# Sixty-eight rows of a short last tile moved into free places of six full feed-forward steps

**Profile.** One profiled execution on the slowest core, in us unless ns is written; L12 is line 12 of the kernel. 1 busy time (PEld: TensorE's weight loads), 2 busy tenths in 40 slices (PEclk: granted clock), 3 DMA queues, 4 the chain that ended last, 5 costly groups with the idle time before them and its releaser, 6 DMA issues.

```text
span 419.7 us, 9980 instructions
## 1 busy us (share of the span) xinstructions
PE 407.2 (97%) x3721; PEld 341.7 (81%) x3721; DVE 325.4 (78%) x884; ACT 259.4 (62%) x504; POOL 179.9 (43%) x261
## 2 busy tenths in 40 slices
PE   6999899999999999989999999999999999999996
PEld 5989899999999999864777766678766876886786
DVE  0477699889798978746799988999999888773652
ACT  1134545466556664579766886678988879265561
POOL 2256434355666465660065535455335442630100
PEclk9899999999999999999999999999999999999999
DMA  7898898777978964314785763224555463203102
GB/s 214 265 234 236 224 220 217 184 176 189 215 182 205 193 178 105 64 39 116 197 227 133 244 198 105 91 67 77 77 92 148 139 133 77 72 6 75 48 21 73
DMA packets 83986, 60.38 MB, mean 144 GB/s; under 512 B 67491, under 2 KB 73484, under 8 KB 83939
## 3 DMA queue, kind: packets, MB, share of 16 engines
q1 hardware_dynamic: 83939, 59.76, 57.5%
HBM read 35.57 MB, written 7.94 MB: 104 GB/s over the span
## 4 chain that ended last, share of the span: by engine, by line
PE 76%; DVE 8%; POOL 5%; ACT 4%; issue 3%; DMA 2%; SPq 1%; DVEq 0%; ACTq 0%; POOLq 0%
PE bank L592 12%; PE bank L820 8%; PE bank L822 8%; PE bank L821 8%; PE bank L796 5%; PE bank L800 5%; PE bank L797 5%; PE bank L799 5%; PE bank L798 5%; PE bank L893 2%; PE bank L650 2%; PE bank L653 2%; DVE x L1334 2%; DMA xa_sb<-in_xa 1%; POOL v L1162 1%
## 5 line engine op out<-in xcount | busy, mean ns | idle before, releaser
L1488 DVE SCALAR_TENSOR_TENSOR glo<-g,up,ghi 128x512 f16<-128x512 f32 (+2 forms) x108 | 81.8, 777 | 31.8 <-ACT ghi L1026 31.6
L820 PE MATMUL bank<-w2hi,ghi 128*128 128x192 f16 (+2 forms) x414 | 101.9, 246 | 0.4 <-ACT ghi L1026 0.4
L821 PE MATMUL bank<-w2lo,ghi 128*128 128x192 f16 (+2 forms) x414 | 101.8, 246 | 0.0
L822 PE MATMUL bank<-w2hi,glo 128*128 128x192 f16 (+2 forms) x414 | 101.8, 246 | 0.0
L1017 ACT ACTIVATE g<-bank,b_sb,down 128x512 f32<-128x512 f32 (+2 forms) x108 | 81.3, 763 | 32.2 <-PE bank L800 28.4
L1026 ACT ACTIVATE ghi<-g,up 128x512 f16<-128x512 f32 (+2 forms) x108 | 76.1, 709 | 0.0
L592 PE MATMUL bank<-wtok_sb,xa_sb 128*128 128x192 f32 x384 | 69.8, 332 | 1.9 <-DMA xa_sb<-in_xa 1.9
L592 PEld LDWEIGHTS bank<-wtok_sb,xa_sb 128*128 128x128 f32 x384 | 62.2, 191 | 2.2 <-DMA xa_sb<-in_xa 2.1
L1162 POOL TENSOR_TENSOR v<-x,v 128x384 f16<-128x384 f32 x32 | 27.6, 863 | 65.8 <-ACT v L962 65.8
L962 ACT CAST v<-x 128x384 f16<-128x384 f32 x32 | 16.4, 513 | 60.1 <-DVE x L1334 60.1
L1177 POOL TENSOR_TENSOR v<-x,v 128x512 f16<-128x512 f32 (+2 forms) x18 | 21.9, 1216 | 53.6 <-ACT v L989 53.3
(11 more groups left out here) (215 smaller groups left out, 945.9 us busy)
## 6 DMA issues: line engine op xcount, KB each, us to landing
xa_sb<-in_xa SPq DMA_DIRECT2D x32, 384.0 KB, 3.7
xb_sb<-in_xb SPq DMA_DIRECT2D x16, 384.0 KB, 4.5
out_ab<-h SPq DMA_DIRECT2D x15, 384.0 KB
wmax<-in_ain SPq DMA_DIRECT2D x5, 768.0 KB, 6.9
aout_sb<-in_aout SPq DMA_DIRECT2D x5, 576.0 KB, 5.5
raw<-in_ain SPq DMA_DIRECT2D x3, 768.0 KB, 5.2
wst<-in_ain SPq DMA_DIRECT2D x2, 768.0 KB, 5.5
h<-in_txtb SPq DMA_DIRECT2D x16, 90.0 KB, 4.0
```

The costliest lines, as they stand in the source:

```text
L820: eng.matmul(out, hi, w2hi[:, q, :], start=(q == 0), stop=False)
L821: eng.matmul(out, hi, w2lo[:, q, :], start=False, stop=False)
L822: mm = eng.matmul(out, lo, w2hi[:, q, :], start=False, stop=(q == KH - 1))
L1488: eng.scalar_tensor_tensor(glo[:, s % 2, q, 0:N], g32[:, u % 4, 0:N], up[:, 3:4], ghi[:, s % 2, q, 0:N], ALU.mult, ALU.subtract).then_inc( ...
```

**Starting point.**

| what | value |
|---|---|
| median of three runs | 421.98 us |
| the profiled execution | 421.48 us, span 419.7 us |
| TensorE (PE) busy | 407.2 us, 97% |
| VectorE (DVE) busy | 325.4 us, 78% |
| ScalarE (ACT) busy | 259.4 us, 62% |
| GpSimd (POOL) busy | 179.9 us, 43% |
| granted TensorE clock, mean | 0.996 |
| share of TensorE in the chain that ended last | 76% |

**Task.**

```python
h = concatenate([tok(x, W, b), txt], axis=1)       # 32 x 273 x 192
h = h + attn(layernorm(h))
# in the feed-forward part:
cls_tokens, patch_tokens = x[:, :6], x[:, 6:]
patch_out = gelu(patch_tokens @ fc1_w.T + fc1_b) @ fc2_w.T + fc2_b
...
h = h + concatenate([cls_out, patch_out], axis=1)
```

**Patch.** The 68 rows of the fifth tile of `hc` are, once attention has been added, stored to device memory and loaded into the class rows' places of `h`: six rows to each of the even tiles 40 to 60, and the last two to tile 62. These are tiles of steps 10 to 15. Step 17 is gone. In step 16, the third and the fourth tile are each counted, added and stored by themselves, and the fourth is summed in the bank that step 17 used. The host picks the 68 rows out of the stored tiles. A second copy of two functions of the same name is dropped.

```diff
+NF = NC - 1
+MOVED_STEP = 10
+N_MOVED = PCL // NCLS
...
-        last_step = N_STEP + 2
+        last_step = N_STEP + 1
...
-            if s >= N_STEP:
-                return (4, PC) if s == N_STEP else (1, PCL)
-            return 4, 128
+            return 4, PC if s == N_STEP else 128
...
-            return ps_last if s == N_STEP + 1 else ps_f2[k // 2]
+            return ps_last if s == N_STEP and k == 3 else ps_f2[k // 2]
...
+            def move_rows():
+
+                eng.wait_ge(hc_ready, NC)
+                eng.dma_start(moved, hc[0:PCL, NF, :]).then_inc(st_moved, 16)
+                eng.wait_ge(st_moved, 16)
+                t = 4 * MOVED_STEP
+                eng.dma_start(h[0:NCLS, t:t + 2 * N_MOVED - 1:2, :],
+                              moved[0:NCLS * N_MOVED].rearrange("(t r) d -> r t d", r=NCLS)).then_inc(ld_moved, 16)
+                eng.dma_start(h[0:PCL - NCLS * N_MOVED, t + 2 * N_MOVED, :],
+                              moved[NCLS * N_MOVED:PCL]).then_inc(ld_moved, 16)
+
             def step(c):
                 if c:
                     turn2(c + 1)
+                if c == MOVED_STEP - 3:
+                    move_rows()
...
-                for first in range(0, n, 2):
-                    last = min(first + 2, n)
+                for first, last in ((0, 2), (2, 3), (3, 4)) if s == N_STEP else ((0, 2), (2, 4)):
                     eng.wait_ge(y_ready, tiles_before(s) + last)
...
-                if after(s, 1) and s != N_STEP + 1:
+                if after(s, 1):
                     eng.wait_ge(y_ready, tiles_before(s))
...
-                    if k % 2 or k == n - 1:
+                    if k % 2 or s == N_STEP and k == 2:
                         mm.then_inc(f2_done, 1)
...
+                if s == MOVED_STEP:
+                    eng.wait_ge(ld_moved, 32)
...
-                    if k % 2 == 0:
-                        eng.wait_ge(f2_done, pairs_before(s) + (k // 2 + 1))
+                    if k % 2 == 0 or s == N_STEP and k == 3:
+                        eng.wait_ge(f2_done, pairs_before(s) + (3 if k == 3 else k // 2 + 1))
...
-_OUT_C = (PC, NC, D)
+_OUT_C = (PC, NF, D)
```

More of the change, by code:

```diff
@@ L86, in build @@
     left = nc.dram_tensor("left", [NB, NL, D], F32).ap()
+    moved = nc.dram_tensor("moved", [PCL, D], F32).ap()
     rows_cls = nc.dram_tensor("rows_cls", [NCLS, NB, D], F32).ap()
@@ L242, in build @@
         ld_gate = sem("ld_gate")
+        st_moved = sem("st_moved")
+        ld_moved = sem("ld_moved")
         st_out = sem("st_out")
@@ L360, in tiles @@
         def tiles(s):
-            if s >= N_STEP:
-                return (4, PC) if s == N_STEP else (1, PCL)
-            return 4, 128
+            return 4, PC if s == N_STEP else 128
         def sums(s, k):
-            return ps_last if s == N_STEP + 1 else ps_f2[k // 2]
+            return ps_last if s == N_STEP and k == 3 else ps_f2[k // 2]
         def rows(s, k):
             if s >= N_STEP:
-                return hc[0:tiles(s)[1], 4 * (s - N_STEP) + k, :]
+                return hc[0:PC, k, :]
             return h[:, s * 4 + k, :]
@@ L377, in rows_some @@
             if s >= N_STEP:
-                return hc[0:tiles(s)[1], 4 * (s - N_STEP) + first:4 * (s - N_STEP) + last, :]
+                return hc[0:PC, first:last, :]
             return h[:, s * 4 + first:s * 4 + last, :]
         def tiles_before(s):
-            return s * 4 if s <= N_STEP + 1 else 4 * (N_STEP + 1) + 1
+            return s * 4
         def pairs_before(s):
-            return s * 2 if s <= N_STEP + 1 else 2 * (N_STEP + 1) + 1
+            return s * 2
         def scores_bank(n):
@@ L566, in step @@
                     return
-                for first in range(0, n, 2):
-                    last = min(first + 2, n)
+                for first, last in ((0, 2), (2, 3), (3, 4)) if s == N_STEP else ((0, 2), (2, 4)):
                     eng.wait_ge(y_ready, tiles_before(s) + last)
-                    g = 4 * (s - N_STEP)
-                    dst = out_c[0:m, g + first:g + last, :] if s >= N_STEP else out_ab[s, :, first:last]
+                    dst = out_c[:, first:last, :] if s == N_STEP else out_ab[s, :, first:last]
                     eng.dma_start(dst, rows_some(s, first, last)).then_inc(st_out, 16)
@@ L578, in _ @@
             schedule(slot, step, {0: load_classes, 16: class_out})
-            eng.wait_ge(st_out, 16 * (N_STEP - 1 + 2 + 2 + 1 + 1))
+            eng.wait_ge(st_out, 16 * (N_STEP - 1 + 2 + 3 + 1))
         @block.tensor
@@ L842, in turn_classes @@
                 mm.then_inc(k_turned, 1)
[L844 to L851, removed]
             def turn_class_peaks():
@@ L1698 @@
     out[1::2, 128:128 + HB], out[1::2, 128 + HB:256] = ab[:, 1, 1, HB:], ab[:, 1, 1, :HB]
-    out[:, 256:] = np.asarray(r["out_c"]).transpose(1, 0, 2).reshape(NC * PC, D)[:NB * MC].reshape(NB, MC, D)
+    own = np.asarray(r["out_c"]).transpose(1, 0, 2).reshape(NF * PC, D)
+    placed = ab[MOVED_STEP:, :, 0, :NCLS].reshape(-1, D)[:PCL]
+    out[:, 256:] = np.concatenate([own, placed]).reshape(NB, MC, D)
     cls = np.asarray(r["out_cls"]).reshape(3, NB, 2, D).transpose(1, 2, 0, 3)
```

**After the run.** Faster: a run takes 0.56% less time than it did.

The changed kernel takes 418.50 us (median of seven runs, 417.89 to 419.01), against 421.04 us for the kernel before in seven runs (420.14 to 422.52). The ratio is 0.9944, with a 95% interval from 0.9926 to 0.9963. That is 2.4 us of 421 (1.6 to 3.1 by the interval).

What follows compares the result with a forecast made beforehand. TensorE, busy 97% of the span, was taken to bound the kernel. The sum, 1.56 us won less 0.2 for the larger last store, near 1.4 us, gave 420.6 us, range 419.0 to 422.0 us.

Steps and rivals of the forecast that it cites:

- the term for the last store: End of the kernel: the store behind the last tile has 119 rows for 68, estimated to give up to 0.2 us back.
- the removed step's first layer: Before step 16's second layer: without these products TensorE waits longer for step 15's outputs on VectorE, so nothing is won.
- the removed step's second layer: End of TensorE's work: the last tile's second-layer products go, outputs 1.56 us apart, so the last output starts some 1.5 us earlier.
- the round trip of the 68 rows: Added store and two loads: rows ready just after 270.7 plus 0.41 us, wanted over 10 us on, so should be hidden.
- The way named to a slower end: Steps 8 to 10: late round trip holds the queue of transposes, TensorE waits some 3 us; then 423.6 us.
- The range: Whole kernel: predicted time between 419.0 and 422.0 us, around 420.6 us.
- A change within 0.5%: Whole kernel: time within 0.5% of the kernel before, given a chance of 0.72.
- faster by more: Whole kernel: faster by over 0.5%, chance 0.21; slower by over 0.5% had 0.07.

**Why the prediction was right about the products, wrong about the last store, and too high in its time.**

The main cause of the measured outcome is that the 18 second-layer products of the last 68 rows are gone from the very end of TensorE's work. Put back alone, they made the kernel 1.4 to 1.5 us slower and moved its last output by 1.46 us. A second, smaller cause is the tail: the last store no longer stands behind a larger one, which gives 0.4 us. Together they are the 2.0 us by which the traces differ from the class sum (VectorE's last sum for the class rows, right before the last outputs of step 15) to the end: 12.6 us before, 10.6 after. The timed difference, 2.4 us (1.6 to 3.1), agrees with that within its interval; the 0.4 us left between the two figures is not explained by a run. What failed in the prediction is the term for the last store, put at up to 0.2 us lost and measured at 0.44 us won, and the base time from which the sum was taken.

- **That the removed step's first layer would win nothing was right.** The prediction said that step 16's second layer waits for VectorE's class sum and step 15's outputs, and that TensorE would only wait longer. It does: the second layer starts 1.66 us after the class sum's start with these products and without them, and TensorE's idle time grew from 0.41 to 1.70 us. With the 30 products put back alone the kernel took 418.33 us, against 418.50 without them.
- **That the removed step's second layer would win 1.56 us was right.** The last output moved by 1.56 us against the class sum. The products start 0.08 us apart (18 of them from 414.87 to 416.37 in the chain of the kernel before, 1.50 us). The Trainium skill gives, on the page "TensorE: Matmul & The Clock Gate", section "Back-to-back issue gap", N / 2.4 + 2.5 ns for an isolated product with N columns at full clock, which by estimate is 82.5 ns for 192; for a stream with a weight load before each product the section says that this counts too little at few columns and too much at many. This trace has a weight load before each product and agrees with the formula at 192 columns (1.50 us for 18).
- **That the last store would give up to 0.2 us back was wrong, and in sign; this is the step that failed.** The prediction put a price on its rows, 119 for 68, and none on what stood in front of it. Before, a store of two tiles was issued at 415.67 and the last store 1.2 us behind it, at 416.90. By the trace's DMA packets (1536 bytes each for a pair, 768 for a single tile and for the 68 rows) the pair's bytes moved until 418.17, and the last store's only from 418.01 on, 1.11 us after its issue. After, the third tile's store goes out by itself at 412.85 and its bytes are done at 414.90; the last store, issued at 414.33, moves its first bytes at 415.09, 0.76 us after its issue. So 0.35 us were the wait behind the pair. Nor did the rows cost anything: the bytes of the 119 rows took 0.87 us, those of the 68 rows 0.94 us. The tail from the last output to the end went from 2.83 to 2.39 us. With the two tiles put back into one pair it was 3.25 us, and the kernel took 419.62 us. Of the 2.0 us, 1.2 thus hang on the split of the last pair: without it, removing the step would have won 0.8 us by the traces (1.0 us timed, 0.5 to 1.6), because of the 1.56 us saved 0.32 would have gone to the second of two outputs in a row and 0.42 to the longer store.
- **That the round trip of the 68 rows would be hidden was right.** The statistics of step 10 start without idle time, 6.8 us after the last load's issue; the kernel before with nothing but the store and the two loads added has a ratio of 1.0002 (0.9988 to 1.0015). The way named to a slower end, a late round trip that holds the queue of transposes, did not happen.
- **The time to which the sum was applied was too high.** The forecast of 420.6 us took 1.4 us from 421.98, the median of three runs. With seven runs the kernel before has 421.04 us, with 29 others 420.81. Of the 2.1 us by which the forecast missed 418.50, 0.9 are this base (421.98 - 421.04) and 0.6 the tail (0.2 lost as forecast against 0.4 won); 0.6 remain (0.3 with 420.81 as the base), which no run explains. The range, from 419.0, was too narrow below: it allowed for little but the forecast sum, while three runs of before spread over 2.4 us. A change within 0.5% was the likeliest case named, at 0.72, and faster by more had 0.21; 0.56% (0.37 to 0.74) came, on the edge between the two.

The tail is seen in the last two columns of the windows, the mean busy share of the 16 DMA engines and the GB/s that they moved. In the kernel before:

```profile
415.00:416.00 1.00, 1.00 (x15) 1.00 (x13) 0.65 (x2) 0.00 (x0) 0.00 (x0) 1.00 0.04 14
416.00:417.00 1.00, 0.35 (x5) 0.14 (x2) 0.41 (x1) 0.00 (x0) 0.00 (x0) 1.00 0.27 57
417.00:418.00 1.00, 0.00 (x0) 0.00 (x0) 0.00 (x0) 0.00 (x0) 0.00 (x0) 1.00 0.37 121
418.00:419.00 1.00, 0.00 (x0) 0.00 (x0) 0.00 (x0) 0.00 (x0) 0.00 (x0) 1.00 0.19 57
```

and in the changed kernel:

```profile
413.00:414.00 1.00, 0.85 (x11) 0.66 (x8) 0.11 (x1) 0.00 (x0) 0.00 (x0) 1.00 0.43 129
414.00:415.00 1.00, 0.00 (x0) 0.00 (x0) 0.31 (x1) 0.00 (x0) 0.00 (x0) 1.00 0.32 104
415.00:416.00 1.00, 0.00 (x0) 0.00 (x0) 0.00 (x0) 0.00 (x0) 0.00 (x0) 1.00 0.33 91
416.00:417.00 1.00, 0.00 (x0) 0.00 (x0) 0.00 (x0) 0.00 (x0) 0.00 (x0) 1.00 0.00 0
```

Before, the last slice with bytes ends at 419, 2.1 us after the end of the last output (416.87); after, it ends at 416, 1.7 us after it (414.31). The slice from 413 still holds the bytes of step 16's first pair alone: those of the third tile start at 414.00 by the packets.

Quarter slices show why the number of rows did not matter. In the kernel before, while only the last store's 68 rows move:

```profile
418.25:418.50 0.25, 0.00 (x0) 0.00 (x0) 0.00 (x0) 0.00 (x0) 0.00 (x0) 1.00 0.26 80
418.50:418.75 0.25, 0.00 (x0) 0.00 (x0) 0.00 (x0) 0.00 (x0) 0.00 (x0) 1.00 0.23 74
```

and in the changed kernel, while only the last store's 119 rows move:

```profile
415.25:415.50 0.25, 0.00 (x0) 0.00 (x0) 0.00 (x0) 0.00 (x0) 0.00 (x0) 1.00 0.44 108
415.50:415.75 0.25, 0.00 (x0) 0.00 (x0) 0.00 (x0) 0.00 (x0) 0.00 (x0) 1.00 0.44 151
```

A share of 0.25 is 4 of 16 engines and 0.44 is 7 of 16. The packets say the same: behind the store of 68 rows stand 4 packets of 4 bytes, behind each store of 119 rows 7. By estimate each engine thus moved 17 rows in either store, and the larger one took no longer.

**What to carry to other kernels.**

Ask of work that is taken off the busiest engine whether it comes before or after that engine's last wait: here 0.9 us of first-layer products stood in the shadow of a wait for VectorE and were worth nothing, and 1.5 us of second-layer products behind the wait were worth all of it. At the end of a program count the bytes that are still to be stored when the last result is ready, with those of the store issued just before, and cut the last stores small. Price a store by the DMA engines that it gets and by what stands in front of it, and not by its rows alone. And before a change of half a per cent is forecast, find a point that both traces share, and take the base time from more than three runs.

**What the runs showed of the hardware.**

- **A last store of twice the bytes was 0.86 us longer.** From the last output's end to the end of the span it took 2.39 us with a last store of 89.2 KB and 3.25 us with one of 178.5 KB (the last two tiles stored as one pair). The Trainium skill, page "DMA: Bandwidth & Descriptors", section "Anatomy of one DMA — SWDGE (gpsimd) path", fits about 2.0 us and bytes at 436 GB/s to one DMA of another kind of queue; by that fit the second tile would add, by estimate, 0.2 us. Here it added four times as much, on 7 of the 16 engines, and the measurement decides.
- **A store issued while the one before it was still moving began later.** Its first bytes moved 1.11 us after its issue in the kernel before and 1.12 us in the same kernel with the move added; with nothing left in front, the last store of the changed kernel needed 0.76 us.
- **A store of 68 rows moved its bytes in no less time than one of 119 rows,** 0.94 against 0.87 us, with about 4 and 7 of the 16 DMA engines busy.
- **The start of the program differed by over 1 us between traces with the same work there.** In the six traces, the last class sum starts at 405.68 to 406.07 us in five and at 407.08 us in the kernel before, whatever the change: with the store and the two loads added to it, which come only at 272 us, the kernel before has 405.96. In its own trace TensorE waited 1.9 us for its first patches and was then granted 0.66 of its clock on average between 10 and 15 us (0.50, the level of 1.2 GHz, between 12 and 14); in the trace of the changed kernel this wait was 0.9 us and the clock stayed at 1.00, the level of 2.4 GHz. The wait alone does not settle the clock: in the kernel with the second-layer products put back it was 2.0 us, and the clock between 10 and 15 us was 1.00. By estimate the lower clock took 1.7 us of TensorE's work (a third of 5 us) in that trace; that it is the cause of the late start is likely but not shown. The run with the lowest mean clock was also the slowest in all three kernels where one went below 0.997: 422.36 us at 0.996 among 29 runs of the kernel before, 422.25 at 0.996 among 12 with the move added, and 420.84 at 0.994 among 12 with the last pair put back.

The windows from 10 to 15 us, of the kernel before (the clock is the third figure from the end):

```profile
10.00:15.00 5.00, 5.00 (x22) 5.00 (x22) 1.19 (x5) 0.64 (x3) 0.75 (x2) 0.66 0.99 335
```

and of the changed kernel:

```profile
10.00:15.00 5.00, 4.72 (x32) 4.37 (x31) 2.20 (x8) 0.65 (x3) 1.21 (x3) 1.00 0.93 327
```
